# A gated cross-attention block with its FFN: scores of two head pairs in a row, quantised activations turned by DMA

**Trace summary.** The page is one execution under the profiler, slowest core; times in us unless marked ns, Lnnn a source line. Parts: engine busy times, 40 slices in busy tenths (PEclk is TensorE's granted clock), DMA queues, the critical chain, the costliest instruction groups (busy, mean ns, idle before and its releaser), DMA issues.

```text
span 1167.3 us, 32324 instructions
## 1 busy us (share of the span) xinstructions
PE 1105.4 (95%) x12170; PEld 746.9 (64%) x12170; DVE 934.5 (80%) x1980; ACT 976.1 (84%) x1866; POOL 767.9 (66%) x835
## 2 busy tenths in 40 slices
PE   2999999999999999999999999999999999999964
PEld 1566666666666666666676666676667666666652
DVE  3896888888887788888888778888888778887864
ACT  3887798988889789888988879898888979988853
POOL 4676666667767666767666766766776666676551
PEclk9999999999999999999999999999999999999986
DMA  8356545544454545554444445365554444345540
GB/s 267 72 97 114 107 110 102 102 103 96 96 116 96 111 100 108 97 99 106 99 112 93 108 92 117 94 111 99 104 99 102 107 106 109 95 94 89 98 93 14
DMA packets 381208, 120.57 MB, mean 103 GB/s; under 512 B 354848, under 2 KB 379904, under 8 KB 381056
## 3 DMA queue, kind: packets, MB, share of 16 engines
q1 hardware_dynamic: 381056, 118.50, 48.0%
HBM read 26.71 MB, written 3.67 MB: 26 GB/s over the span
## 4 chain that ended last, share of the span: by engine, by line
PE 76%; DVE 8%; issue 5%; ACT 4%; DVEq 3%; POOL 2%; DMA 1%; POOLq 1%; ACTq 0%
PE work L737 16%; PE work L738 15%; PE work L739 15%; PE ps_s L756 10%; PE ps_o L737 3%; PE ps_o L738 3%; PE ps_o L739 3%; PE work L819 3%; DVEq L621 2%; PE work L850 2%; PE work L844 2%; PE work L810 2%; ACT prob L520 1%; DVE qs L629 1%; DVE attn L594 1%
## 5 line engine op out<-in xcount | busy, mean ns | idle before, releaser
L361 POOL TENSOR_TENSOR pn<-prob,pn 112x750 f16<-112x750 f32 x256 | 405.0, 1592 | 213.4 <-DVE pn L667 148.4
L520 ACT ACTIVATE prob<-ps_s,neg_max 112x375 f32<-112x375 f32 x512 | 265.3, 572 | 73.0 <-DVE neg_max L660 70.4
L660 DVE TENSOR_REDUCE neg_max<-ps_s 112x2 f32<-112x750 f32 x256 | 239.4, 935 | 66.7 <-PE ps_s L756 66.7
L737 PE MATMUL work<-z,wkv_h 128*128 128x375 f16 x512 | 167.6, 327 | 7.8 <-POOL z L382 6.6
L737 PE MATMUL ps_o<-v_h,pt 128*128 128x65 f16 (+1 forms) x1536 | 164.9, 195 | 7.4 <-DMA pt<-pn 7.4
L739 PE MATMUL work<-z,wkv_l 128*128 128x375 f16 x512 | 166.4, 325 | 0.0
L738 PE MATMUL work<-z,wkv_h 128*128 128x375 f16 x512 | 166.0, 324 | 0.0
L738 PE MATMUL ps_o<-v_l,pt 128*128 128x65 f16 (+1 forms) x1536 | 165.1, 193 | 0.0
L739 PE MATMUL ps_o<-v_h,pt 128*128 128x65 f16 (+1 forms) x1536 | 164.7, 193 | 0.0
L737 PEld LDWEIGHTS ps_o<-v_h,pt 128*128 128x128 f16 (+1 forms) x1536 | 143.7, 97 | 24.2 <-DMA pt<-pn 9.2
L738 PEld LDWEIGHTS ps_o<-v_l,pt 128*128 128x128 f16 (+1 forms) x1536 | 142.8, 99 | 14.8
(11 more groups left out here) (131 smaller groups left out, 2732.1 us busy)
## 6 DMA issues: line engine op xcount, KB each, us to landing
ctx_in<-in_ctx SPq DMA_DIRECT2D x32, 375.0 KB
pt<-pn SPq DMA_TRANSPOSE x256, 3.2
x_in<-in_x SPq DMA_DIRECT2D x32, 112.0 KB, 5.9
x_res<-in_x SPq DMA_DIRECT2D x28, 128.0 KB, 2.5
out<-y SPq DMA_DIRECT2D x28, 128.0 KB, 2.0
stage<-in_wkv SPq DMA_DIRECT2D x2, 1024.0 KB, 10.0
stage<-in_w SPq DMA_DIRECT2D x2, 1024.0 KB, 11.2
stage<-in_wq SPq DMA_DIRECT2D x1, 1024.0 KB, 9.0
```

The costliest lines, as they stand in the source:

```text
L361: g.tensor_tensor(pn[p % PBUF][:, 1, :, 0:SK], prob[:, p % 2], pn[p % PBUF][:, 0, :, 0:SK], ALU.subtract).then_inc(p_lo, 1)
L520: i = a.activation(prob[:, p % 2, h, :], ps_s[0:SQ, h, 0:SK], ACT.Exp, bias=neg_max[:, h:h + 1])
L660: v.tensor_reduce(neg_max[:, :], ps_s[0:SQ, 0:2, 0:SK], X, ALU.max, negate=True).then_inc(max_ready, 1)
L737: t_.matmul(dst, sh, mh, start=(n == 0), stop=False)
```

**Starting point.**

| | before |
|---|---|
| profiled execution, time / span | 1169.56 / 1167.3 us |
| granted TensorE clock, mean | 0.987 |
| TensorE matmul busy | 1105.4 us (95%), 12170 matmuls |
| ScalarE busy | 976.1 us (84%) |
| VectorE busy | 934.5 us (80%) |
| GpSimd busy | 767.9 us (66%) |
| share of the DMA engines, first queue | 48.0% |
| DMA of the turned probabilities, issue to landing | 3.2 us, 256 times |
| TensorE's share of the chain that ended last | 76% |

**Task.**

```python
def xattn(x, latents, shift, scale, ...):        # x = ctx, latents = layernorm(x rows)
    xn, ln = layernorm(x, ln1_w, ln1_b), layernorm(latents, ln2_w, ln2_b)
    q = ln @ Wq                                   # 256 -> 1024
    k, v = split(xn @ Wkv)                        # 256 -> 2 x 1024
    # 16 heads of 64
    q = q * (1 + scale) + shift                   # by batch and head
    attn = softmax(einsum('bihd,bjhd->bhij', q, k) * 64 ** -0.5)
    return einsum('bhij,bjhd->bihd', attn, v).reshape(b, -1, 1024) @ Wout

def bitlinear(x, w, b):                           # act_quant: rows to -128..127; weight_quant: -1, 0, 1
    return einsum('bsd,fd->bsf', act_quant(rmsnorm(x)), weight_quant(w)) + b

x = x + tanh(g_xattn) * xattn(ctx, layernorm(x), ...)
x = x + tanh(g_ffn) * bitlinear(gelu(bitlinear(layernorm(x), w1, b1)), w2, b2)   # 256 -> 1024 -> 256
```

**Modification.** The scores get four PSUM banks (even and odd pairs have their own), and in TensorE's list the blocks of two pairs stand side by side; the value products have one bank instead of two and are normalised by quarters of the heads; the work banks are three instead of four. The quantised rows XT and HT are turned by a DMA transpose into an SBUF tile and clipped from there. Six pads instead of four hold the probabilities. The FFN's hidden tiles lie in the part of the staging buffer that held the second FFN weight. The load of x is a step of its own, and the lists of all engines are new. The diff, cut:

```diff
-PBUF = 4
-WORK_BANKS = 4
+PBUF = 6
+WORK_BANKS = 3
...
 ORDER["PE"] = [
-    ("K5", 0), ("K7", 0), ("V00", 0), ("A4", -1), ("S0", 0), ("V01", 0), ("A5", -1), ("V02", 0),
-    ("S1", 0), ("K0", 1), ("Q1", 0), ("A6", -1), ("S2", 0), ("OO0", -1), ("XT", -2), ("K1", 1),
-    ("A7", -1), ("K2", 1), ("V10", 0), ("ZX", 1), ("S3", 0), ("V11", 0), ("A0", 0), ("F0", -2),
-    ("K3", 1), ("S4", 0), ("OO1", -1), ("F1", -2), ("K4", 1), ("HT", -3), ("A1", 0), ("S5", 0),
-    ("WO", -1), ("V12", 0), ("Z1", 2), ("Q0", 1), ("S6", 0), ("F2", -3), ("Z0", 2), ("K6", 1),
-    ("A2", 0), ("A3", 0), ("S7", 0),
+    ("V02", 0), ("V00", 0), ("S0", 0), ("S1", 0), ("V01", 0), ("A5", -1), ("Q1", 0), ("K0", 1),
+    ("S2", 0), ("S3", 0), ("OO0", -1), ("A6", -1), ("K1", 1), ("A7", -1), ("ZX", 1), ("V10", 0),
+    ("V11", 0), ("K2", 1), ("A0", 0), ("S4", 0), ("S5", 0), ("F0", -2), ("K3", 1), ("OO1", -1),
+    ("A1", 0), ("V12", 0), ("F1", -2), ("S6", 0), ("S7", 0), ("F2", -3), ("Z0", 2), ("WO", -1),
+    ("K4", 1), ("A2", 0), ("Q0", 1), ("A3", 0), ("K7", 1), ("K5", 1), ("Z1", 2), ("A4", 0),
+    ("K6", 1),
 ]
...
 ORDER["SP"] = [
-    ("ST", -4), ("T6", -1), ("T7", -1), ("RS", -1), ("T0", 0), ("T1", 0), ("T2", 0), ("LD", 3),
-    ("T3", 0), ("T4", 0), ("T5", 0),
+    ("LX", 4), ("T4", 1), ("T5", 1), ("T6", 1), ("ST", -2), ("T7", 1), ("T0", 2), ("XD", 0),
+    ("HD", -1), ("T1", 2), ("LD", 5), ("T2", 2), ("RS", 1), ("T3", 2),
 ]
...
-        ot_h, ot_l = (stage[:, RC * i:RC * (i + 1)].bitcast(F16).rearrange("p (c q) -> p c q", c=IC) for i in range(2))
+        ot = stage[:, 0:2 * RC].bitcast(F16).rearrange("p (h a c q) -> p h a c q", h=2, a=2, c=IC // 2)
...
-        neg_max, row_inv = sb("neg_max", [SQ, 2]), sb("row_inv", [SQ, H])
+        neg_max, row_inv = sb("neg_max", [SQ, 4]), sb("row_inv", [SQ, H])
...
-        hid_g = sb("hid_g", [P, FF])
-        hid_q = sb("hid_q", [P, FF], F16)
+        hid_g, late = stage[:, 10 * INNER:11 * INNER], stage[:, 11 * INNER:12 * INNER].bitcast(F16)
+        hid_q, hqt = late[:, 0:FF], late[:, FF:2 * FF].rearrange("p (c q) -> p c q", c=FF // P)
         ssq, g_ve, g_rs = (sb(n, [P, 1]) for n in ("ssq", "g_ve", "g_rs"))
         amax2, clip2, inv2, qs2, deq2, deq2t = (sb(n, [P, 1]) for n in ("amax2", "clip2", "inv2", "qs2", "deq2", "deq2t"))
-        hqt = sb("hqt", [P, FF // P, P], F16)
+        xqt_r, hqt_r = sb("xqt_r", [P, KC, P], F16), sb("hqt_r", [P, FF // P, P], F16)
...
-        ps_s = st.enter_context(nc.psum_tensor("ps_s", [P, 2, HALF], F32))
-        ps_o = st.enter_context(nc.psum_tensor("ps_o", [P, 2, HALF], F32))
+        ps_s = st.enter_context(nc.psum_tensor("ps_s", [P, 4, HALF], F32))
+        ps_o = st.enter_context(nc.psum_tensor("ps_o", [P, 1, HALF], F32))
...
-                sp.dma_start(x_in[:], x[b]).then_inc(x_loaded, 16)
...
-                sp.dma_start_transpose(pt[p % PBUF][:].rearrange("p a h t q -> p (a h t) q")[:, :, 0:SQ],
-                                       pn[p % PBUF][:].rearrange("p a h k -> p (a h k)")).then_inc(turned[p % PBUF], 16)
+                sp.dma_start_transpose(pt[g % PBUF][:].rearrange("p a h t q -> p (a h t) q")[:, :, 0:SQ],
+                                       pn[g % PBUF][:].rearrange("p a h k -> p (a h k)")).then_inc(turned[g % PBUF], 16)
+
+            def turn_quantised(t):
+                sp.wait_ge(xq_ready, t + 1)
+                if t > 0:
+                    sp.wait_ge(x_clipped, t)
+                sp.dma_start_transpose(xqt_r[:], xq[:]).then_inc(x_turned, 16)
+
+            def turn_hidden(t):
+                sp.wait_ge(hq_ready, t + 1)
+                if t > 0:
+                    sp.wait_ge(h_clipped, t)
+                sp.dma_start_transpose(hqt_r[:], hid_q[:]).then_inc(h_turned, 16)
...
+                if name == "XD":
+                    turn_quantised(b)
+                if name == "HD":
+                    turn_hidden(b)
...
+                if name == "LX" and b > 0:
+                    sp.wait_ge(ctx_normed, b)
+                    sp.dma_start(x_in[:], x[b]).then_inc(x_loaded, 16)
...
-                        i = a.activation(prob[:, p % 2, h, :], ps_s[0:SQ, h, 0:SK], ACT.Exp, bias=neg_max[:, h:h + 1])
+                        i = a.activation(prob[:, p % 2, h, :], ps_s[0:SQ, 2 * (p % 2) + h, 0:SK], ACT.Exp, bias=neg_max[:, 2 * (p % 2) + h:2 * (p % 2) + h + 1])
...
+                    if b == 0:
+                        act.wait_ge(tern_ready[1], 1)
...
-            def normalise_heads(b, half):
-                n, heads = H // 2, ps_o[0:SQ, :, 0:4 * VW].rearrange("p b (h e) -> p b h e", e=VW)
-                inv = row_inv[:, n * half:n * (half + 1)].rearrange("p (b h) -> p b h", b=2)
-                dve.wait_ge(pv_done, b * PAIRS + 4 * (half + 1))
-                v.reciprocal(inv, heads[:, :, :, DH])
-                dve.drain()
-                v.tensor_tensor(attn[:, half * HALF:(half + 1) * HALF].rearrange("p (b h d) -> p b h d", b=2, d=DH),
-                                heads[:, :, :, 0:DH], inv.unsqueeze(3).broadcast_to([SQ, 2, n // 2, DH]),
+            def normalise_heads(b, quarter):
+                n, heads = H // 4, ps_o[0:SQ, 0, 0:4 * VW].rearrange("p (h e) -> p h e", e=VW)
+                inv = row_inv[:, n * quarter:n * (quarter + 1)]
+                dve.wait_ge(pv_done, b * PAIRS + 2 * (quarter + 1))
+                v.reciprocal(inv, heads[:, :, DH])
+                dve.drain()
+                v.tensor_tensor(attn[:, quarter * D:(quarter + 1) * D].rearrange("p (h d) -> p h d", d=DH),
+                                heads[:, :, 0:DH], inv.unsqueeze(2).broadcast_to([SQ, n, DH]),
                                 ALU.mult).then_inc(o_normed, 1)
...
-                    v.tensor_reduce(neg_max[:, :], ps_s[0:SQ, 0:2, 0:SK], X, ALU.max, negate=True).then_inc(max_ready, 1)
+                    v.tensor_reduce(neg_max[:, 2 * (p % 2):2 * (p % 2) + 2], ps_s[0:SQ, 2 * (p % 2):2 * (p % 2) + 2, 0:SK], X, ALU.max, negate=True).then_inc(max_ready, 1)
...
-                    dve.wait_ge(full[BANK["XT", b]], USE["XT", b])
-                    v.tensor_scalar(xqt[:].rearrange("p c q -> p (c q)"), work[:, BANK["XT", b], :].bitcast(F16)[:, 0:KC * P],
-                                    -QMAX - 1, QMAX, ALU.max, ALU.min).then_inc(evacuated[BANK["XT", b]], 1)
+                    dve.wait_ge(x_turned, 16 * (b + 1))
+                    v.tensor_scalar(xqt[:], xqt_r[:], -QMAX - 1, QMAX, ALU.max, ALU.min).then_inc(x_clipped, 1)
                 if name == "HTE":
-                    dve.wait_ge(full[BANK["HT", b]], USE["HT", b])
-                    v.tensor_scalar(hqt[:].rearrange("p c q -> p (c q)"), work[:, BANK["HT", b], :].bitcast(F16)[:, 0:FF // P * P],
-                                    -QMAX - 1, QMAX, ALU.max, ALU.min).then_inc(evacuated[BANK["HT", b]], 1)
+                    dve.wait_ge(h_turned, 16 * (b + 1))
+                    if b > 0:
+                        dve.wait_ge(full[BANK["F2", b - 1]], USE["F2", b - 1])
+                    v.tensor_scalar(hqt[:], hqt_r[:], -QMAX - 1, QMAX, ALU.max, ALU.min).then_inc(h_clipped, 1)
...
-                if g > 0:
-                    pe.wait_ge(exp_done, g)
+                if g > 1:
+                    pe.wait_ge(exp_done, g - 1)
...
-                        i = t_.matmul(ps_s[0:SQ, h, 0:SK], q[r, p, :], k[r, p, :], start=(n == 0), stop=(n == 2))
+                        i = t_.matmul(ps_s[0:SQ, 2 * (p % 2) + h, 0:SK], q[r, p, :], k[r, p, :], start=(n == 0), stop=(n == 2))
...
-                pe.wait_ge(turned[p % PBUF], 16 * ((b * PAIRS + p) // PBUF + 1))
-                if p % 4 == 0 and b * PAIRS + p > 0:
-                    pe.wait_ge(o_normed, 2 * b + p // 4)
+                g = b * PAIRS + p
+                pe.wait_ge(turned[g % PBUF], 16 * (g // PBUF + 1))
+                if p % 2 == 0 and b * PAIRS + p > 0:
+                    pe.wait_ge(o_normed, 4 * b + p // 2)
...
-                if name == "XT":
-                    pe.wait_ge(xq_ready, b + 1)
-                    for c in range(KC):
-                        i = t_.transpose(wh[:, c * P:(c + 1) * P], xq[:, c * P:(c + 1) * P], ident_h[:])
-                if name == "HT":
-                    pe.wait_ge(hq_ready, b + 1)
-                    for c in range(FF // P):
-                        i = t_.transpose(wh[:, c * P:(c + 1) * P], hid_q[:, c * P:(c + 1) * P], ident_h[:])
...
-                    results(b, ["XT"])
+                    pe.wait_ge(x_clipped, b + 1)
...
-                    results(b, ["HT"])
+                    pe.wait_ge(h_clipped, b + 1)
```

More of the change, by code:

```diff
@@ L100 @@
     ("BA", 0), ("BB", 0), ("BS", 0), ("WKL", 0), ("WQL", 0), ("BA", 1), ("KL0", 0), ("BB", 1),
[10 rows of a table removed]
[8 rows of a table added]
 ]
 ORDER["POOL"] = [
-    ("ZS1", 1), ("PL7", -1), ("XQ", -2), ("PL0", 0), ("QS1", 0), ("LNA", 2), ("PL1", 0), ("PL2", 0),
-    ("XB", -2), ("HQ", -3), ("PL3", 0), ("ZXS", 1), ("PL4", 0), ("PL5", 0), ("RM2", -2), ("RM1", -1),
-    ("QS0", 1), ("ZS0", 2), ("PL6", 0),
```

(64 more changed lines are left out.)

**Estimate beforehand.** TensorE was taken as the limit over the long middle, busy 495.30 of 500 us. The sum was 1169.6 - 26 - 15 + 12 + 4 = 1144.6, say 1144 us, with a range of 1122 to 1167 us.

**After the run.** The edit saved 1.9% of the run time.

| | before | after |
|---|---|---|
| median (4 runs each) | 1169.26 us | 1147.72 us (1146.78 to 1148.09) |
| ratio, 95% interval | 1 | 0.9814 (0.9802 to 0.9827) |
| span of the profiled execution | 1167.3 us | 1146.2 us |
| TensorE matmul busy | 1105.4 us | 1069.4 us |
| TensorE not busy | 61.9 us | 76.8 us |

The kernel is 21.5 us faster. The two starts in the table, taken from the score matmuls in the two timelines, split the time. The middle saves 1.37 us a batch, which over 32 batches would be 43.9 us. The span shrank by 21.1 us. So 22.8 us were given back in the head and the tail. 16.1 us of them are longer stops of TensorE there, up to the first of the two starts and from the second on (53.8 to 69.9 us); in the middle its stops fell by 1.2 us. The other 6.7 us, among them matmuls at a lower granted clock, were not taken apart.

A forecast was written before the change was run, and what follows sets the result against it.

The forecast's parts named there:

- the pairing of score blocks: TensorE's stream: two score blocks in a row save nearly one 0.2 us transition per two blocks, 128 times, about 26 us.
- The turns: TensorE's stream: removing the transposes of quantised hidden and input rows saves 0.55 us for each of 28 token tiles, 15 us.
- The failed step: Steady part: with three work banks, TensorE's waits for lower K, ScalarE and VectorE grow from 5.9 to some 18 us.
- the shared weight buffer: Steady part: sharing the weight buffer costs nothing.
- The two DMA turns in the last tile's chain: Tail: two 3 us DMA transposes replace short TensorE transposes in the serial chain, adding 4 us.
- The pads: Probabilities' buffers: six pads remove a wait that hardly cost anything; no term in the sum.
- The forecast's strongest way to a slower kernel: V projection's bank emptied late: 1.5 us more lost in each of 32 batches, about 1192 us; chance of slower 0.10.

**Why the prediction was right in the time and wrong in some of its steps.**

The forecast was 1144 us from 1169.6: 26 us saved by putting two score blocks in a row, 15 us saved by taking the turns of the quantised rows off TensorE, 12 us lost to waits for three work banks in the steady part, 4 us lost in the tail. It came to 1147.72 us.

The main cause of the 21.5 us is the pairing of score blocks. TensorE is the limit in the middle of the kernel (before the change it was busy for 819.44 of 827.52 us there), and each change between 128-row and 64-row weights costs it time; the pair pays it once. By the distances of starts the pairs save 0.97 us a batch, 0.24 us for each of the 128 blocks that now follow another, or 31 us in 32 batches, where 0.2 us each and 26 us were forecast. With the blocks apart again and all else changed, the kernel took 1179.54 us, 31.8 us more than the changed kernel and 9.2 us more than the kernel before, which took 1170.38 us beside it. So without the pairs everything else in the change gains nothing; as the blocks were parted by moving other jobs, which then wait 0.15 us a batch, part of the 9.2 us belongs to that. Pairs alone in the kernel before were not run.

- The turns: that 15 us would leave the stream was right (0.49 us a batch, 15.7 us in 32). That they were a term of their own was not. With only the turns put back on TensorE, each in a work bank, the changed kernel took 1187.71 us, 40 us more: a batch took 1.58 us longer, of which the transposes are 0.49 us and the wait of a K job for its bank 0.86 us. With the DMA turns alone in the kernel before, and the clip of the hidden rows later in VectorE's list, it took 1181.48 us, 11 us more than the kernel before beside it. Its middle was as fast as before, as the second FFN layer waited 0.39 us a batch for the rows, and the 11 us were lost in the last batches. The four score banks of the pairs leave three for work, and taking the turns out of those banks is part of what makes three enough. The Trainium skill's page "VectorE: DVE Perf Modes", section Rules for kernel authors, says to transpose 128x128 on TensorE if a PSUM destination is fine. By duration the runs agree: eight blocks took TensorE 1.03 us at the low clock of the tail, and the DMA 3.08 us from issue to the clip. By the kernel's time they agree for the old lists with four work banks (1181.48 us by DMA, 1170.38 us on TensorE), and differ for the new lists with three (1147.72 us by DMA, 1187.71 us on TensorE), where a PSUM bank was the dear thing.
- The failed step: "I expect them and like waits ... to grow to some 18 us", 12 us in the steady part for three banks. There they did not grow: from 200 to 1000 us TensorE was idle for 6.8 us, before for 8.1 us, though ScalarE was at 90% and VectorE at 86% from 600 to 1100 us. By the periods, the 1.37 us saved a batch are 0.97 us of pairs and 0.49 us of turns less 0.09 us for all else, banks and new lists together: some 3 us in 32 batches. The number of banks taken alone is anything but harmless: the kernel before with three banks took 1428.7 us. The new lists, made for three and with the turns off TensorE, avoid it.
- In its place stands the head, which the forecast did not look at. In the first 150 us TensorE was idle for 37.0 us, before for 27.0 us. One stop of 6.63 us came from the load of x for batch 1 behind 3 MB of weights, and the granted clock was 0.60 from 35 to 42 us. With that load ahead of the weights the kernel took 1142.22 us, 5.5 us less. The rest of the head's loss was not taken apart by a run, nor was the shared weight buffer, which the forecast put at nothing for the steady part, tried alone.
- The two DMA turns in the last tile's chain were forecast at 4 us, which was right: 24.0 us from the last residual sum to the end became 27.9 us. From the first score block of batch 28 to the end, though, TensorE was idle for 32.3 us, before for 26.8 us.
- The pads: the forecast gave them nothing, and with four instead of six the changed kernel took 1144.02 us.
- The forecast's strongest way to a slower kernel, 1.5 us lost in each batch because a V job's bank is emptied late, did not come. With the turns on TensorE about 1.1 us of it does: 0.86 us ahead of a K job and 0.24 us ahead of a V job.

In sum, the steady part was forecast to save 29 us (26 and 15 less 12) and saved 43.9 us by its period in 32 batches; the ends were forecast to give back 4 us and gave back 22.8 us. The two errors, 14.9 and 18.8 us, nearly cancelled, so it is luck that the time came out so close.

**What to carry to other kernels.**

Where TensorE is the limit, read what a block costs from the distance of starts, with its entry and exit: blocks of another weight shape are cheaper side by side, 0.24 us here for each block that follows another. Ask of each transpose not only what it takes on TensorE but which PSUM bank it holds, and do not price a bank from a list that was made for another number of banks: one bank fewer cost the old lists 260 us and the new ones nearly nothing. When a load becomes a step of its own, check what now stands ahead of it in the queue for the first batches, where nothing hides it.

**What the runs showed of the hardware beyond this.**

- The first DMA queue moved 118.50 MB in 381,056 packets at 48.0% of 16 engines before, and 127.68 MB in 418,688 packets at 63.5% after. That is 23.5 ns of engine time a packet on the mean before (0.480 x 16 x 1167.3 us / 381,056) and 27.8 ns after, 18% more, and the residual rows landed in 4.1 us instead of 2.5. VectorE waited 15.7 us for those rows in the middle of the kernel after, off TensorE's path. The new transposes are not the main reason: with the turns back on TensorE the changed kernel moved the 381,056 packets of the kernel before, at 28.2 ns each (56.6%, span 1185.8 us), and the rows landed in 4.3 us; with the DMA turns alone in the old lists it was 25.1 ns (55.7%, span 1177.1 us) and 2.4 us. It comes with the new lists, that is, with when the transfers are issued; which of them meet was not tested.
- After the stop of 6.63 us K matmuls started every 0.31 us instead of every 0.16 us: the low one of the two clock levels, 1.2 GHz instead of 2.4 GHz. After the stop of 1.86 us in the kernel with the earlier load K matmuls still started every 0.16 us, but from 32.54 us on Q matmuls started every 0.09 us instead of every 0.05 us; the granted clock was 0.82 from 28 to 35 us and 0.94 from 35 to 42 us.
- At the start of the program the granted clock of the profile does not tell the level: it says 1.00 from 20 to 28 us, yet K matmuls started every 0.31 us until 26.7 us in the kernel after and until 27.8 us in the kernel before.
